# Softmax denominators in the ring of score banks, and the last tiles of a query block summed on TensorE

## The edit

The denominators of a block no longer go into `top[q % 2]` but into one slot of the ring of score banks (for the last block of a group: into `top[0]`). The context stays in its bank until the final multiplication reads it there, so the copy is gone. The last tile of blocks 1 to 9, and the last two of blocks 10 to 15, are not added by VectorE: the matmuls with ones take them from their `prob` buffers and accumulate them in PSUM with `psum_k` (block 1 has no add at all). The denominators of a block come two tiles after its last one, in place of three or four. A bank of values is taken again after `ctx_out` in place of `rden_ready`. The order of `denominators` and the first two output projections is turned around, and the ring starts at slot 0 in every group, so that the first part of the down projection runs early in every group.

```diff
--- before.py
+++ after.py
@@ -51,9 +51,7 @@
 PAIR = 2 * P
 NP = 5
 LAG = 2
-CLAG = 2
-DLAG = 4
-DLAG0 = 3
+DLAG = 2
 BOUND = 60.0
 BOUND_KV = 1e9
 EARLY, LATE = range(5), range(5, E)
@@ -63,7 +61,10 @@
 FIRST = [TILES.index((q, q)) for q in range(NQ)]
 LAST = [FIRST[q] + q for q in range(NQ)]
 NT = len(TILES)
-ADDS = NT - NQ
+
+BY_PE = [0] + [1] * 9 + [2] * (NQ - 10)
+ADDED = [t for q in range(NQ) for t in range(FIRST[q] + 1, LAST[q] + 1 - BY_PE[q])]
+ADDS = len(ADDED)
 
 
 
@@ -75,12 +76,32 @@
 
 def denominators_at(t):
 
-    return [q for q in range(NQ) if LAST[q] + (DLAG0 if q < TB else DLAG) == t]
+    return [q for q in range(NQ) if LAST[q] + DLAG == t]
+
+
+def ring_of(g):
+
+
+    uses = []
+    for t in range(FIRST[TB * g], LAST[TB * g + TB - 1] + 1):
+        uses += [("scores", 2 * t), ("scores", 2 * t + 1)]
+        uses += [("den", q) for q in denominators_at(t) if q >= TB * g]
+    return uses
+
+
+RING = [ring_of(g) for g in range(NG)]
+RING_AT = [{use: n for n, use in enumerate(RING[g])} for g in range(NG)]
 
 
 def adds_until(t):
 
-    return t - TILES[t][0] if t != FIRST[TILES[t][0]] else t - TILES[t][0] + 1
+    return sum(a <= t for a in ADDED)
+
+
+def left_to_pe(t):
+
+    q = TILES[t][0]
+    return t > LAST[q] - BY_PE[q] or FIRST[q] + 1 not in ADDED
 
 
 
...
...
@@ -310,17 +330,18 @@
 
             return LOW[j - 2] if g == 0 and j >= 2 else top[j % 2][:, :]
 
-        def free_slot(g):
-
-            return (2 * FIRST[TB * (g + 1) % NQ] + 2) % 3
-
-        def early_down(g):
-
-            return free_slot(g) == 5 % 3
+        def score_half(g, u):
+
+            return sc[:, RING_AT[g]["scores", u] % 3, :, :]
+
+        def den_bank(q):
+
+            g = q // TB
+            return sc[:, RING_AT[g]["den", q] % 3, 0, :] if q % TB < TB - 1 else top[0][:, :]
 
         def down_bank(g, t):
 
-            return LOW[2 * free_slot(g) + t] if t < 2 else top[t - 2][:, :]
+            return LOW[4 + t] if t < 2 else top[t - 2][:, :]
 
         block = ctx.enter_context(nc.Block())
 
@@ -545,16 +566,16 @@
                     if t >= NP:
                         act.wait_ge(pv_done, count(b, pv_done, PV_ORDER.index(t - NP) + 1))
                         old = t - NP
-                        if TILES[old][0] == 0:
-                            act.wait_ge(summed, count(b, summed, 1))
+                        if left_to_pe(old):
+                            act.wait_ge(summed, count(b, summed, TILES[old][0] + 1))
                         else:
-                            act.wait_ge(add_v, count(b, add_v, adds_until(old)))
+                            act.wait_ge(add_v, count(b, add_v, adds_until(max(old, FIRST[TILES[old][0]] + 1))))
                     if q and q % TB == 0 and t == FIRST[q]:
                         act.wait_ge(h_done, count(b, h_done, E * (q // TB)))
                     for half in range(2):
                         act.wait_ge(scored, count(b, scored, 2 * t + half + 1))
                         nc.scalar.activation(prob[t % NP][:, half * HW:(half + 1) * HW],
-                                             sc[:, (2 * t + half) % 3, :, :].rearrange("p m n -> p (m n)"), ACT.Exp,
+                                             score_half(q // TB, 2 * t + half).rearrange("p m n -> p (m n)"), ACT.Exp,
                                              scale=SCALE).then_inc(exped, 1)
 
                 def split_high_context(g, t):
@@ -764,18 +785,11 @@
                     with dve.Else():
                         row_maxima(g)
 
-                def copy_context(q):
-
-                    dve.wait_ge(pv_done, count(b, pv_done, LAST[q] + 1))
-                    at = (q % TB) * P
-                    nc.vector.tensor_copy(ctxn[:, :, at:at + P],
-                                          top[q % 2][:, :].rearrange("p (j q) -> p j q", j=HJ)).then_inc(ctx_copied, 1)
-
                 def normalise_context(q):
                     if q:
                         dve.wait_ge(ctx_out, count(b, ctx_out, q))
                     dve.wait_ge(summed, count(b, summed, q + 1))
-                    nc.vector.transpose(rden[:, :], top[q % 2][:, :]).then_inc(rden_ready, 1)
+                    nc.vector.transpose(rden[:, :], den_bank(q)).then_inc(rden_ready, 1)
                     dve.wait_ge(rden_ready, count(b, rden_ready, q + 1))
                     nc.vector.reciprocal(rden_few[:, :], rden[:, :].rearrange("p (n f) -> p n f", f=HD)[:, :, 0]
                                          ).then_inc(rden_few_ready, 1)
@@ -783,8 +797,10 @@
                     nc.vector.transpose(rden[:, :], rden_few[:, :].rearrange("p (n f) -> p n f", f=1)
                                         .broadcast_to([P, BT // HD, HD])).then_inc(rden_turned, 1)
                     dve.wait_ge(rden_turned, count(b, rden_turned, q + 1))
+                    dve.wait_ge(pv_done, count(b, pv_done, LAST[q] + 1))
                     at = (q % TB) * P
-                    nc.vector.tensor_tensor(ctxn[:, :, at:at + P], ctxn[:, :, at:at + P],
+                    nc.vector.tensor_tensor(ctxn[:, :, at:at + P],
+                                            top[q % 2][:, :].rearrange("p (j q) -> p j q", j=HJ),
                                             rden[:, :].rearrange("p (j q) -> p j q", j=HJ),
                                             ALU.mult).then_inc(ctx_out, 1)
 
@@ -904,14 +920,11 @@
                     for t in range(t0, t1 + 1):
                         if t > t1 - 2:
                             split_low_context(g, t - t1 + 1)
-                        if t != FIRST[TILES[t][0]]:
+                        if t in ADDED:
                             add(t)
-                        if t - CLAG >= t0 and t - CLAG in LAST:
-                            copy_context(LAST.index(t - CLAG))
                         for q in denominators_at(t):
                             if q >= TB * g:
                                 normalise_context(q)
-                    copy_context(TB * (g + 1) - 1)
                     split_low_context(g, 2)
                     normalise_context(TB * (g + 1) - 1)
                     split_low_context(g, 3)
@@ -943,7 +956,8 @@
                 if j >= 2:
                     pe.wait_ge(low_out, count(b, low_out, 5 * g + j))
                 else:
-                    pe.wait_ge(rden_ready, count(b, rden_ready, TB * g - 1 + j))
+                    freed = (rden_ready, ctx_out)[j]
+                    pe.wait_ge(freed, count(b, freed, TB * g))
                 for c in range(DC):
                     last = product(q_bank(g, j), (wq_hi, wq_lo), (xT_hi, xT_lo), c, slice(j * P, (j + 1) * P))
                 last.then_inc(projected, 1)
@@ -1011,14 +1025,23 @@
                                                  start=True, stop=True).then_inc(max_scored, 1)
                     pe.wait_ge(max_ready, count(b, max_ready, g + 1))
 
+                def ring_free(g, n):
+
+                    if n >= 3:
+                        kind, i = RING[g][n - 3]
+                        if kind == "scores":
+                            pe.wait_ge(exped, count(b, exped, i + 1))
+                        else:
+                            pe.wait_ge(rden_ready, count(b, rden_ready, i + 1))
+
                 def scores(t, g, shift):
                     q, k = TILES[t]
                     slot, at = (q % TB) // 2, (q % 2) * P
                     for half in range(2):
                         u = 2 * t + half
-                        if u >= 3:
-                            pe.wait_ge(exped, count(b, exped, u - 2))
-                        if u == 2 * FIRST[TB * g] + 2:
+                        at_ring = RING_AT[g]["scores", u]
+                        ring_free(g, at_ring)
+                        if at_ring == 2:
                             with pe.If(b > 0) if g == 0 else nullcontext():
                                 pe.wait_ge(resid2, count(b - (g == 0), resid2, TB * ((g - 1) % NG) + (2 if g else TB)))
                                 pe.sem_inc(waited_apart, 1)
@@ -1026,7 +1049,7 @@
                             c = 2 * half + m
                             if t == FIRST[q] and q % 2 == 0:
                                 pe.wait_ge(stack_in[slot][c], count(b, stack_in[slot][c], 64 * (g + 1)))
-                            dst = sc[:, u % 3, m, :]
+                            dst = score_half(g, u)[:, m, :]
                             last = nc.tensor.matmul(dst, k_st[:, k * P:(k + 1) * P],
                                                     q_st[slot][:, c * HJ:(c + 1) * HJ, at:at + P],
                                                     start=True, stop=not shift)
@@ -1045,7 +1068,7 @@
                         pe.wait_ge(masked, count(b, masked, 2 * (q + 1)))
                     if t == PV_ORDER[FIRST[q]]:
                         if q % TB >= 2 or q // TB == 0 and q >= 2:
-                            pe.wait_ge(rden_ready, count(b, rden_ready, q - 1))
+                            pe.wait_ge(ctx_out, count(b, ctx_out, q - 1))
```

(36 more changed lines are left out.)

## The computation

```python
x = L0_attn_x                                   # (2, 2048, 512), float32
qkv = jnp.einsum('bsd,ed->bse', x, Wqkv_w) + Wqkv_b
q = qkv[..., :D_MODEL]                          # 16 heads of 32
k = qkv[..., D_MODEL:D_MODEL + HEAD_DIM]        # one key head for all
v = qkv[..., D_MODEL + HEAD_DIM:]               # one value head for all
scores = jnp.einsum('bqhd,bkd->bhqk', q, k) * scale
scores = jnp.where(causal[None, None], scores, min_val)
attn = jax.nn.softmax(scores, axis=-1)
ctx = jnp.einsum('bhqk,bkd->bqhd', attn, v)
out = jnp.einsum('bsd,ed->bse', ctx, out_w) + out_b
x = _layernorm(x + out, axis=-1)
# mixture of experts: top 2 of 8, in bfloat16, weighted by the softmax of their scores
x1 = jax.lax.ragged_dot(xb, w1b, gs)
x3 = jax.lax.ragged_dot(xb, w3b, gs)
h = jax.nn.silu(x1) * x3
routed = jax.lax.ragged_dot(h, w2b, gs)
x = _layernorm(x + scattered(routed * top_scores), axis=-1)
```

## Baseline

| | |
|---|---|
| median of three runs | 1268.18 us |
| the profiled execution | 1268.32 us, span 1266.6 us |
| TensorE (PE) busy | 1100.3 us, 87% of the span |
| VectorE (DVE) busy | 1018.5 us, 80% |
| ScalarE (ACT) busy | 712.2 us, 56% |
| GpSimd (POOL) busy | 204.4 us, 16% |
| chain that ended last | PE 52%, DVE 30%, issue 12% |
| mean granted TensorE clock | 0.94 of full speed |

### Profiler output for the unedited kernel

One profiled execution on the slowest core, in us unless ns is written; L12 is line 12 of the kernel. 1 busy time (PEld: TensorE's weight loads), 2 busy tenths in 40 slices (PEclk: granted clock), 3 DMA queues, 4 the chain that ended last, 5 costly groups with the idle time before them and its releaser, 6 DMA issues.

```text
span 1266.6 us, 17814 instructions
## 1 busy us (share of the span) xinstructions
PE 1100.3 (87%) x5720; PEld 528.0 (42%) x5744; DVE 1018.5 (80%) x1169; ACT 712.2 (56%) x828; POOL 204.4 (16%) x153
## 2 busy tenths in 40 slices
PE   5389988998999998988986989989899999898876
PEld 4136433642335533334642743364333554333342
DVE  3186699769998689999668668985999968999955
ACT  5254467346873486876435337734777547687711
POOL 4230132101112011111022103120211101111000
PEclk9599999998999998998998998999999999899988
DMA  9902530063001630000152163016300144000000
GB/s 215 222 11 70 112 86 2 34 133 101 1 1 35 134 101 1 1 2 35 35 142 62 36 132 100 1 35 134 100 1 1 35 101 101 1 1 1 2 1 34
DMA packets 65682, 74.41 MB, mean 59 GB/s; under 512 B 14224, under 2 KB 48016, under 8 KB 65552
## 3 DMA queue, kind: packets, MB, share of 16 engines
q1 hardware_dynamic: 49968, 58.74, 18.2%
q0 software_dynamic: 13584, 11.54, 6.0%
q10 hardware_dynamic: 2000, 2.51, 0.6%
HBM read 25.58 MB, written 8.39 MB: 27 GB/s over the span
## 4 chain that ended last, share of the span: by engine, by line
PE 52%; DVE 30%; issue 12%; ACT 2%; SPq 2%; POOL 1%; DMA 1%; DVEq 1%; ACTq 0%; POOLq 0%
DVE psum_k L722 19%; PE sc L1030 11%; PE sc L930 9%; PE bank L1052 9%; PE bank L930 7%; PE sc L1160 6%; PE bank L1064 3%; PE sc L1175 2%; SPq L343 2%; ACT prob L556 2%; DVE stats L803 2%; DVE res L800 1%; PE sc L1106 1%; DVE q_lo L795 1%; PE bank L1168 1%
## 5 line engine op out<-in xcount | busy, mean ns | idle before, releaser
L556 ACT ACTIVATE prob<-sc 128x1024 f32<-128x1024 f32 x544 | 525.3, 1025 | 212.4 <-PE sc L1030 197.0
L722 DVE TENSOR_TENSOR psum_k<-psum_k,prob 128x2048 f32<-128x2048 f32 x210 | 501.5, 2388 | 5.3
L1030 PE MATMUL sc<-q_st,k_st 128*128 128x512 f32 x1088 | 342.6, 437 | 30.6 <-DMA q_st<-q_lo 21.7
L1030 PEld LDWEIGHTS sc<-q_st,k_st 128*128 128x128 f32 x1088 | 192.2, 197 | 289.9 <-ACT prob L556 195.9
L1052 PE MATMUL bank<-prob,v_sb 128*32 128x512 f32 x2176 | 293.5, 616 | 0.9 <-POOL prob L446 0.9
L446 POOL TENSOR_SCALAR_AFFINE_SELECT prob<-prob 128x1024 f32<-128x1024 f32 x64 | 119.0, 1905 | 618.9 <-ACT prob L556 618.9
L1160 PE MATMUL sc<-prob,w_sb 128*128 128x512 bf16 x488 | 119.2, 384 | 5.5 <-DVE prob L876 3.4
L722 DVE TENSOR_TENSOR psum_k<-prob 128x2048 f32<-128x2048 f32 x30 | 70.4, 2345 | 35.4 <-POOL prob L446 31.6
L1052 PEld LDWEIGHTS bank<-prob,v_sb 128*32 128x32 f32 x2176 | 44.2, 109 | 108.5 <-issue 90.9
L1064 PE MATMUL bank<-psum_k,ones 128*32 128x512 f32 x240 | 40.0, 745 | 54.2 <-DVE ctxn L771 54.2
L930 PE MATMUL bank<-q_st,wq_hi 128*128 128x512 f32 x240 | 81.1, 403 | 0.0
(11 more groups left out here) (123 smaller groups left out, 1024.0 us busy)
## 6 DMA issues: line engine op xcount, KB each, us to landing
q_st<-q_hi SPq DMA_DIRECT2D x128, 128.0 KB, 2.7
q_st<-q_lo SPq DMA_DIRECT2D x128, 128.0 KB, 2.7
res<-in_x SPq DMA_DIRECT2D x8, 1024.0 KB, 5.3
res<-ob_sb POOLq DMA_DIRECT2D x8, 1024.0 KB, 10.0
out_x<-res SPq DMA_DIRECT2D x32, 256.0 KB, 6.1
res<-in_xT SPq DMA_DIRECT2D x7, 1024.0 KB, 5.0
w_sb<-in_w POOLq DMA_DIRECT2D x8, 256.0 KB, 13.9
prob<-in_wqkvT ACTq DMA_DIRECT2D x4, 288.0 KB, 5.9
```

Source lines behind the costliest of these rows:

```text
L556: nc.scalar.activation(prob[t % NP][:, half * HW:(half + 1) * HW], sc[:, (2 * t + half) % 3, :, :].rearrange("p m n -> p (m n)"), ACT.Exp, ...
L722: nc.vector.tensor_tensor(acc[:, :], first[:, :], prob[t % NP][:, :], ALU.add).then_inc(add_v, 1)
L1030: last = nc.tensor.matmul(dst, k_st[:, k * P:(k + 1) * P], q_st[slot][:, c * HJ:(c + 1) * HJ, at:at + P], start=True, stop=not shift)
```

## A guess before measuring

VectorE was taken to limit attention until, after the change, TensorE binds. Minus 59, minus 25, plus 43, plus 8 and minus 3 us made minus 36: 1232 us, 8 times in 10 between 1214 and 1253.

## On the chip

The edit saved 3.1% of the run time.

The changed kernel takes 1226.40 us, the median of four runs from 1222.65 to 1230.70; the kernel before took 1263.88 us beside it (four runs). The ratio is 0.9686 with a 95% interval of 0.9649 to 0.9723: 37 us, 3.1%, faster.

What follows compares the result with a forecast made beforehand.

Steps and rivals of the forecast that it cites:

- the terms of the sum: Whole kernel: minus 59, minus 25, plus 43, plus 8 and minus 3 us, together minus 36, giving 1232 us.
- the held score slot: Attention: denominators hold one of three score slots until VectorE has transposed them, after the next block's first add; plus 8 us.
- VectorE is the limit; once its work falls below TensorE's, the stops go.: Attention, block 14: VectorE's work falls from about 37 us to 31, below TensorE's near 35; TensorE's denominator stops go.
- The copy as 32 times 0.67 us of VectorE: Attention: the change takes 32 context copies of 0.67 us from VectorE, beside 42 adds of about 98 us.
- The stops: TensorE at the denominators, waiting for VectorE's last add and context copy: 59.3 us in all go, minus 59.
- the new stops: TensorE in attention: waits for the score slot the denominators hold until VectorE transposes them; plus 8 us.
- The 42 sources: Attention: the 42 tiles summed by TensorE lie wholly on the path, about 1.03 us each; plus 43 us.
- The slow stretches: TensorE running slowly behind 22 stops at the denominators: these go, up to 1.4 us each; minus 25 us.
- the early down projection: Every group: starting the down projection early gives a few microseconds back; minus 3 us.
- The way to a slower end: Each block's third score tile waits 3 us; about 28 blocks lose 84 us, 1281 us; slower by over 1%: 0.06.
- TensorE as the new limit: Attention, block 14: TensorE becomes the limit with 15 tiles of 2.12 us and three denominator sources, near 35 us.

## Looking back

### Why the prediction was right, and where its reason fell short

I forecast 1232 us and faster; 1226.4 was measured, 37 us below the kernel before. The total held, and so did the forecast that lighter sums on VectorE free TensorE of most of its stops. The cause that I gave for the stops was only a part of it, and the terms of the sum missed by up to 10.5 us, partly against each other.

**The main cause.** Before, TensorE stopped for 59.3 us in front of the denominators of its query blocks, because they went into the context's bank and had to wait for VectorE's copy of it. The copy was late for two reasons: VectorE was behind with its adds in the long blocks, and the copy stood in its queue behind the next block's first add, which waits for the next block's exponentials and its mask. The change removes both, the first by 42 adds fewer, the second by a bank of the ring for the denominators; 17.5 us of stops were left, and 1.3 for the held score slot. The adds are shown by one edit: the changed kernel with all adds back on VectorE took 1291.0 us in place of 1226.4, with 112.7 us of stops. The copy's place is shown by another: in the kernel before, with the last tiles summed by TensorE and the denominators asked for one tile earlier, the copy moved ahead of that add brought 1212.2 us in place of 1266.1, and the stops fell from 48.4 to 6.9. Each hides the other: the copy moved alone gave 12 us (1252.1 against 1264.3), the lighter sums with the earlier denominators nothing (1266.1 against 1266.2), all of it 52. What the lighter sums give with the denominators at their old place was not measured.

**"VectorE is the limit; once its work falls below TensorE's, the stops go."** True inside the change, as the 65 us between 1226.4 and 1291.0 show, but not enough by itself. With the 42 adds taken off VectorE in the kernel before, and the denominators one tile earlier, VectorE's busy time fell by 104 us, the stops only from 59.3 to 48.4, and the time not at all. At the end of block 14 of that kernel VectorE was idle for 4.40 us and the denominators still waited: the copy came after an add that wasn't ready. By an estimate from its rows most of these stops would be gone with the denominators one tile (2.12 us) later (10.3 us left of the 42.1 in groups 1 to 3), so how much of them is the copy's place and how much the earlier asking stays open. The step that I left out is to be seen in the kernel before as well. I wrote that TensorE waits for the last tile's add and the copy, but between the two stands the next block's first add:

```profile
552.82 3.06 DVE L722 TENSOR_TENSOR psum_k<-psum_k,prob 128x2048 f32<-128x2048 f32 x1
...
553.82 1.06 PE L1052 MATMUL bank<-prob,v_sb 128*32 128x512 f32 x8
555.80 2.27 DVE L722 TENSOR_TENSOR psum_k<-prob 128x2048 f32<-128x2048 f32 x1
558.00 0.67 DVE L771 COPY ctxn<-bank 128x512 f32<-128x512 f32 x1
```

The last values of block 14 were done at 550.6. TensorE came to the denominators at 554.9, VectorE's last add of the block ended at 555.88, the next block's first add came next, the copy ran from 558.00 and TensorE went on at 558.7: of 3.8 us, 1.0 was load, 2.1 the place in the queue, 0.7 the copy. The wait's own label named the copy and not the adds, and I read it as the end of a backlog.

**The copy as 32 times 0.67 us of VectorE.** Right that it hardly counts as work: put back into the changed kernel, off the denominators' way, it left the time at 1222.2 us. As a link between the last values and the denominators it was worth far more than its length.

**The terms of the sum.** The stops and the new stops: I took off 59 and added 8, minus 51 in all. 17.5 us were left for adds and 1.3 for the held score slot, so 40.5 went, 10.5 less than forecast. The 42 sources: I put 43; measured were 36.1, 0.86 us each (the third source began 1.72 us after the first), because I had counted the end of the last matmul with each source. The slow stretches: I took off 25, and no row measures them by themselves. TensorE's busy time rose by 11.5 us with 36.1 of new sources, so everything else ran 24.6 us shorter; 14.8 of it can be read off the matmuls of the scores (342.6 to 332.7 us) and of the values (293.5 to 288.6), whose number is the same. The profile before lacks the records of 24 of the 512 bfloat16 matmuls of the experts, up to 3.5 us of busy time, so the 24.6 may be 28. Named terms: minus 40.5, minus 24.6, plus 36.1, together minus 29.0. The other 9.0 us of the 38.0 between the two profiles (5.5, if the missing records are counted) are small idle gaps of TensorE that I can't ascribe; the early down projection, which I put at 3, was not run by itself. That the total came within 6 us is in part luck, since the misses cancel.

**The way to a slower end, the held score slot.** It stayed away: 1.3 us of TensorE. (The 84 us that I gave it don't lead to my 1281 us either: 1232 less 8 plus 84 is 1308.) It is real, though. With all adds back on VectorE it cost 16.3 us, and that kernel took 1291.0 us, slower than before: the denominators then come due two tiles after a block, and ahead of the output projections at a group's end, sooner than the sums are ready (112.7 us of stops). The forecast didn't see that the ring and the fewer adds need each other.

**TensorE as the new limit.** Nearly right (chain 70% PE), but not the only one: with one more tile of each block from block 3 on left to TensorE the kernel took 1214.2 us, although each such source costs 0.86 us; I had expected 1231 to 1248. The stops and slow stretches that went with it only paid for the sources; the rest came out of idle time that I can't ascribe.

**The clock.** After the stop of 3.8 us in block 14 TensorE's granted clock was 0.50 for 3 us, then 1.00; eight denominator matmuls took 1.94 us in place of 1.06. After the change it stays at 1.00 there, and the mean went from 0.94 to 0.96. The length of the stop doesn't settle it: before, a stop of 1.86 us was followed by eight denominator matmuls in 1.93 us once (at 186.7) and in 1.06 another time (at 812.6). The Trainium skill, "TensorE: Matmul & The Clock Gate", section "What's actually happening", has the same two rates, 1.2 and 2.4 GHz, with the rate set by how busy the array has been; the trace agrees in that 0.50 and 1.00 are what it shows behind the stop of 3.8 us and in the steady work around it.

### What to carry to other kernels

Where an engine waits for a short instruction, look at what stands ahead of that instruction in its engine's queue and what that one waits for, before counting the load: here two statements in exchanged order were worth 54 us once the load was off, and 12 with it. Test two suspected causes of one wait one at a time and together, since each hides the other, and keep all else as it is: the lighter sums were tried in the kernel before only with the denominators one tile earlier, and their own worth there stayed open. Asking for a result earlier pays only together with having it earlier: the change without the lighter sums cost 25 us.

### What the runs showed that I had not expected

GpSimd's mask of two halves took 5.44 us while VectorE was adding, and 2.32 us while VectorE was idle; over the kernel its mean fell from 1905 to 1388 ns with no change to it. The adds beside it take 3.07 us in place of 2.30. So adds taken from VectorE make the next block's mask earlier too. The Trainium skill, "GPSIMD Engine Reference", section "1. Specifications", says that GpSimd shares its SBUF interfaces with VectorE, with contention when a VectorE instruction has two inputs in SBUF, as the add has; the trace agrees.

The kernel that keeps the copy but makes it first, with the sums by TensorE, is 14 us faster than the changed kernel, although it does more work on VectorE. Its stops are 10.6 us shorter (6.9 against 17.5), its idle time without a releaser at the groups' ends is 18.0 against 26.7, and it asks for the denominators three tiles after a block in place of two, at a group's end behind two output projections. Which of these makes the difference was not separated.
